# Attention: a third bank for the scores of the maxima, one bank for the work on the images behind, and that work in small steps over two images

**Trace summary.** How to read it: one execution, slowest core, us unless ns; L and a number is a source line. 1 busy time by engine, 2 the same in 40 slices (tenths; PEclk the granted TensorE clock), 3 DMA queues, 4 the chain that set the end, 5 groups by cost and what they waited for, 6 DMA issues and landing times. The chain is left out here.

```text
span 2075.2 us, 33837 instructions
## 1 busy us (share of the span) xinstructions
PE 1869.8 (90%) x12215; PEld 1299.7 (63%) x12215; DVE 1295.3 (62%) x4064; ACT 986.5 (48%) x1714; POOL 835.5 (40%) x1169
## 2 busy tenths in 40 slices
PE   6999999968999999999999933999999999999996
PEld 3667776652444444444444422888888898889985
DVE  3565666638878877888888656454555555555553
ACT  1455544433556555556556612454445544454430
POOL 2455555553333333333333302344445444444421
PEclk9999999977999999999999976999999999999997
DMA  2266666673454454445444213242333333332356
GB/s 67 92 214 216 215 212 209 203 263 104 113 146 133 122 136 122 133 113 144 133 124 132 74 41 112 33 90 42 84 67 71 65 62 69 67 89 42 46 159 213
DMA packets 181694, 247.40 MB, mean 119 GB/s; under 512 B 29197, under 2 KB 144406, under 8 KB 175383
## 3 DMA queue, kind: packets, MB, share of 16 engines
q1 hardware_dynamic: 155604, 210.74, 33.2%
q0 software_dynamic: 24576, 33.57, 9.9%
q10 hardware_dynamic: 1348, 0.93, 0.1%
HBM read 127.20 MB, written 117.44 MB: 118 GB/s over the span
## 5 line engine op out<-in xcount | busy, mean ns | idle before, releaser
L1076 DVE CUSTOM_DVE_ANT_0 sums_seen<-s_ps,future 128x512 bf16<-128x512 f32 (+3 forms) x1024 | 446.5, 485 | 113.6 <-PE s_ps L906 111.0
L1054 ACT ACTIVATE prob<-s_ps 128x512 f32<-128x512 f32 x640 | 363.0, 599 | 292.5 <-PE s_ps L922 287.8
L1218 POOL TENSOR_SCALAR_AFFINE_SELECT prob<-prob 128x256 f32<-128x256 f32 (+1 forms) x640 | 231.7, 363 | 452.8 <-ACT prob L1054 442.8
L1447 PE MATMUL out_ps<-w_part,h_part 128*128 128x256 f32 x3072 | 365.7, 280 | 10.9 <-DVE out_part L1592 10.9
L1431 PE MATMUL h_ps<-exT_part,w_part 128*128 128x512 f32 x1536 | 363.4, 396 | 7.0 <-DVE exT_part L1547 7.0
L1447 PEld LDWEIGHTS out_ps<-w_part,h_part 128*128 128x128 f32 x3072 | 358.1, 189 | 12.5 <-DVE out_part L1592 12.5
L1391 POOL DMA_INDIRECT acc<-out,rows x128 | 201.9, 1577 | 404.5 <-DVE out L1595 394.5
L1431 PEld LDWEIGHTS h_ps<-exT_part,w_part 128*128 128x128 f32 x1536 | 289.5, 190 | 69.8 <-DVE exT_part L1547 7.6
L1492 ACT ACTIVATE h_raw<-h_ps,b 128x512 f32<-128x512 f32 x256 | 176.3, 688 | 311.2 <-issue 202.2
L906 PE MATMUL s_ps<-k_stack,q_stack 96*128 96x512 bf16 (+3 forms) x1024 | 261.4, 318 | 61.4 <-DVE mx L1076 47.3
L1571 DVE TENSOR_TENSOR h_part<-h_raw,h_part 128x512 fp32r<-128x512 f32 x256 | 177.2, 692 | 197.7 <-ACT h_part L1492 197.7
(11 more groups left out here) (182 smaller groups left out, 2304.4 us busy)
## 6 DMA issues: line engine op xcount, KB each, us to landing
qk_dram<-qk_parts SPq DMA_DIRECT2D x64, 384.0 KB, 3.4
q_stack<-qk_dram SPq DMA_DIRECT2D x32, 768.0 KB, 6.3
k_stack<-qk_dram SPq DMA_DIRECT2D x32, 768.0 KB, 8.8
qk_dram<-qk_parts SPq DMA_DIRECT2D x64, 256.0 KB, 3.4
v_dram<-v_out SPq DMA_DIRECT2D x16, 1024.0 KB, 5.8
v<-v_dram SPq DMA_DIRECT2D x16, 1024.0 KB, 5.7
w_raw<-in_W SPq DMA_DIRECT2D x16, 1024.0 KB, 5.9
x_in<-in_x SPq DMA_DIRECT2D x16, 512.0 KB, 6.8
```

What stands on the lines that cost most here:

```text
L1054: nc.scalar.activation(prob[:, j % SLOTS, f, :], s2_ps[:, (j * FILLS + f) % 2, :], ACT.Exp, scale=DK ** -0.5).then_inc(s.e_done, 1)
L1076: last = nc.vector.tensor_tensor_reduce(spare[2 * x + n][:, 0:size], s1_ps[:, x, col:col + size], keep.future[:, N - size:N], 1.0, MASKED, ...
L1218: nc.gpsimd.affine_select(out=block, in_=block, compare_op=ALU.is_ge, fill=0.0, base=0, pattern=[[0, len(cols)], [1, P]][2 - len(block.sha ...
L1447: mm = pe.matmul(out_ps[:, i % 2, 0:C], h1[g % 2][a][:, f, i * P:(i + 1) * P], w2[c][:, f, :], start=(f == 0 and j == 0), stop=(f == FB - ...
```

**Timings so far.**

- median of three executions: 2073.59 us
- profiled execution, its own time: 2076.89 us
- its span in the profile: 2075.2 us
- TensorE matmuls (PE) busy: 1869.8 us, 90%
- weight loads (PEld) busy: 1299.7 us, 63%
- VectorE (DVE) busy: 1295.3 us, 62%
- ScalarE (ACT) busy: 986.5 us, 48%
- GpSimd (POOL) busy: 835.5 us, 40%
- L1076, maxima of the scores, on DVE: 446.5 us busy; 113.6 us idle before it
- L1054, exponential, on ACT: 363.0 us busy; 292.5 us idle before it
- L906, scores of the maxima, on PE: 261.4 us busy; 61.4 us idle before it

**Reference program.**

```python
def _L1_attn_ref(x, w_qkv, b_qkv, w_out, b_out):
    ...
    scores = jnp.einsum('bhqd,bhkd->bhqk', q, k) * scale
    causal = jnp.tril(jnp.ones((T, T), dtype=bool))
    scores = jnp.where(causal, scores, -jnp.inf)
    attn_w = jax.nn.softmax(scores, axis=-1)
    attn = jnp.einsum('bhqk,bhkd->bhqd', attn_w, v)
    attn = attn.transpose(0, 2, 1, 3).reshape(B, T, C)
    return attn @ w_out + b_out
...
t = t + _L1_attn_ref(_ln_t(t), ...)
t = t + _L1_ffn_ref(_ln_t(t), ...)      # logits = einsum('bsh,eh->bse', _ln_t(t), Wg); softmax over the experts
```

**Change tried.**

- The scores for the maxima get three banks in place of two, and VectorE's scrap tiles six in place of four. `find_max` waits for the fill three before.
- The work on images behind has one bank in place of two. The turned halves of a tensor go through it one after the other, each read by ScalarE (`aT_ready`, `u2T_ready`) before the next is written. The projection goes by quarters of the tokens, two quarters in the bank at a time.
- This work is put between the fills at named places (step, fill), in steps 3 to 7 for the image before (`b - 1`) and in steps 0 to 4 for the one before that (`b - 2`: normalisation, second transpose, gates). At the end the second part of image 14 and all of image 15 are left to do.
- The normalisation moves from VectorE to ScalarE (scale and bias; GpSimd makes the bias with two more small operations).
- The cut of the maxima into two bf16 parts moves from VectorE to GpSimd, and the tile of the maxima is doubled. The attention output of a quad is normalised by VectorE one step later, behind the first fill of a step.

The core of the diff (of `back`, `residual` and the old placing of pieces on ScalarE and VectorE the removed lines are mostly left out; they stand in the kernel above):

```diff
+    S1_BANKS = 3
+    TURN_ATTENDED, READ_ATTENDED = ((3, 2), (3, 4)), ((3, 3), (4, 0))
+    BACK = ((4, 1), (4, 4), (5, 3), (6, 0))
+    RESIDUAL = ((5, 0), (6, 1), (5, 2), (5, 4), (6, 3), (7, 1), (7, 3))
+    NORM = ((0, 1), (0, 3), (1, 0), (1, 2))
+    TURN_NORMED, READ_NORMED = ((1, 3), (2, 0)), ((1, 4), (2, 1))
+    GATE_PRODUCT, READ_GATES, TURN_GATES, EXP_GATES = (2, 2), (2, 3), (3, 0), (3, 2)
+    GATES = ((3, 1), (3, 3), (3, 4), (4, 0))
...
-        mx = m.sb("mx", [P, SQ])
+        mx = [m.sb(f"mx{i}", [P, SQ]) for i in range(2)]
...
-        spare = [m.sb(f"sums_seen{i}", [P, N], BF16) for i in range(4)]
-        s1_ps = m.psum("s1_ps", [P, 2, 512])
+        spare = [m.sb(f"sums_seen{i}", [P, N], BF16) for i in range(2 * S1_BANKS)]
+        s1_ps = m.psum("s1_ps", [P, S1_BANKS, 512])
         s2_ps = m.psum("s2_ps", [P, 2, 512])
         o_ps = m.psum("o_ps", [P, 2, 512])
-        back_ps = m.psum("back_ps", [P, 2, 512])
-        gateT_ps, gate_bank = back_ps[:, 0, 0:P], back_ps[:, 1, 0:P]
+        back_ps = m.psum("back_ps", [P, 512])
+        gateT_ps, gate_bank = back_ps[:, 0:P], back_ps[:, P:2 * P]
         gate_ps = gate_bank.rearrange("p (t e) -> p t e", e=EC)[:, :, 0:E]
-        y_ps = back_ps[:, :, :].rearrange("p a n -> p (a n)").rearrange("p (t c) -> p t c", c=C)
+        y_ps = back_ps[:, :].rearrange("p (t c) -> p t c", c=C)
...
-            def store_back(b):
+            def store_sum(b):
                 sp.wait_ge(s.t2_ready, 2 * b + 2)
                 sp.dma_start(acc_v[b], t2[:, :, :]).then_inc(s.t2_stored, 16)
+
+            def store_normed(b):
                 sp.wait_ge(s.u2_ready, b + 1)
                 sp.dma_start(u2_v[b], u2[:, :, :]).then_inc(s.u2_stored, 16)
...
-                if j == 7 and past(b, 1):
-                    store_back(b - 1)
+                if j == 7 and b >= 1:
+                    store_sum(b - 1)
+                if j == 2 and b >= 2:
+                    store_normed(b - 2)
...
-                if past(b, 1) or j * FILLS + f >= 2:
-                    pe.wait_ge(s.max_done, n - 1)
+                if n >= S1_BANKS:
+                    pe.wait_ge(s.max_done, n - S1_BANKS + 1)
...
-            def back(b, slot, piece):
...
+            def turn_attended(b, slot, k):
+                if k == 0:
                     pe.wait_ge(s.o_read, QUADS * (b + 1))
+                    if b >= 1:
+                        pe.wait_ge(s.gate_step, 4 * b - 2)
+                else:
+                    pe.wait_ge(s.aT_ready, KC * b + k)
+                for t in range(NB):
+                    mm = pe.transpose(back_ps[:, t * P:(t + 1) * P], attn[slot][:, t, k * P:(k + 1) * P], keep.ident[:, :])
+                mm.then_inc(s.aT_done, 1)
+
+            def project_back(b, t):
+                if t == 0:
+                    pe.wait_ge(s.aT_ready, KC * (b + 1))
+                if t == 2:
+                    pe.wait_ge(s.t2_ready, 2 * b + 1)
+                for k in range(KC):
+                    mm = pe.matmul(y_ps[:, t % 2, :], aT[:, k, t * P:(t + 1) * P], keep.wout[:, k, :],
+                                   start=(k == 0), stop=(k == KC - 1))
+                if t % 2:
+                    mm.then_inc(s.y_done, 1)
+
+            def turn_normed(b, k):
+                if k == 0:
+                    pe.wait_ge(s.u2_ready, b + 1)
+                else:
+                    pe.wait_ge(s.u2T_ready, KC * b + k)
+                for t in range(NB):
+                    mm = pe.transpose(back_ps[:, t * P:(t + 1) * P], u2[:, t, k * P:(k + 1) * P], keep.ident[:, :])
+                mm.then_inc(s.u2T_done, 1)
+
+            def gates(b):
+                pe.wait_ge(s.u2T_ready, KC * (b + 1))
+                for k in range(KC):
                     for t in range(NB):
+                        mm = pe.matmul(gateT_ps[t * EC:(t + 1) * EC, :], keep.wgT[:, k, :], u2T[:, k, t * P:(t + 1) * P],
+                                       start=(k == 0), stop=(k == KC - 1))
+                mm.then_inc(s.gateT_done, 1)
...
+                    if b >= 1 and (j, f) in TURN_ATTENDED:
+                        turn_attended(b - 1, 1 - slot, TURN_ATTENDED.index((j, f)))
+                    if b >= 1 and (j, f) in BACK:
+                        project_back(b - 1, BACK.index((j, f)))
+                    if b >= 2 and (j, f) in TURN_NORMED:
+                        turn_normed(b - 2, TURN_NORMED.index((j, f)))
+                    if b >= 2 and (j, f) == GATE_PRODUCT:
+                        gates(b - 2)
+                    if b >= 2 and (j, f) == TURN_GATES:
+                        turn_gates(b - 2)
...
-                if past(b, 1) and j in (3, 4, 6, 7):
-                    back(b - 1, 1 - slot, (3, 4, 6, 7).index(j))
...
+            def read_turned(b, k):
+                act.wait_ge(s.aT_done, KC * b + k + 1)
+                nc.scalar.copy(aT[:, k, :], back_ps[:, :]).then_inc(s.aT_ready, 1)
+
+            def read_normed(b, k):
+                act.wait_ge(s.u2T_done, KC * b + k + 1)
+                nc.scalar.copy(u2T[:, k, :], back_ps[:, :]).then_inc(s.u2T_ready, 1)
+
+            def read_gates(b):
+                act.wait_ge(s.gateT_done, b + 1)
+                nc.scalar.copy(gateT[:, :], gateT_ps).then_inc(s.gateT_ready, 1)
+
+            def exp_gates(b):
+                act.wait_ge(s.gate_step, 4 * b + 2)
+                nc.scalar.activation(gate[:, :, :], gate[:, :, :], ACT.Exp).then_inc(s.gate_exp, 1)
+
+            def norm(b, t):
+                if t == 0:
+                    act.wait_ge(s.rstd2_ready, b + 1)
+                    if past(b, 1):
+                        act.wait_ge(s.u2_stored, 16 * b)
+                last = nc.scalar.activation(u2[:, t, :], t2[:, t, :], ACT.Identity, bias=shift[:, t:t + 1],
+                                            scale=rstd[:, t:t + 1])
+                if t == NB - 1:
+                    last.then_inc(s.u2_ready, 1)
...
+                    if b >= 1 and (j, f) in READ_ATTENDED:
+                        read_turned(b - 1, READ_ATTENDED.index((j, f)))
+                    if b >= 2 and (j, f) in NORM:
+                        norm(b - 2, NORM.index((j, f)))
+                    if b >= 2 and (j, f) in READ_NORMED:
+                        read_normed(b - 2, READ_NORMED.index((j, f)))
+                    if b >= 2 and (j, f) == READ_GATES:
+                        read_gates(b - 2)
+                    if b >= 2 and (j, f) == EXP_GATES:
+                        exp_gates(b - 2)
...
-                link = chain(dve, s.max_step, 2, unit)
-                link(nc.vector.transpose(mxT[:, :], mx[:, :]))
-                if past(b, 1) or quad > 1:
-                    dve.wait_ge(mrow_loaded[quad % 2], ROW_LOADS * (QUADS // 2 * b + quad // 2))
-                high, low = mrow[quad % 2][:, 0, :], mrow[quad % 2][:, 1, :]
-                link(nc.vector.tensor_copy(high, mxT[:, :]))
-                nc.vector.tensor_tensor(low, mxT[:, :], high, ALU.subtract).then_inc(s.mrow_ready, 1)
+                if past(b, 1) or quad > 0:
+                    dve.wait_ge(s.mrow_ready, unit)
+                nc.vector.transpose(mxT[:, :], mx[quad % 2][:, :]).then_inc(s.max_turned, 1)
...
+            def residual(b, i):
+
+                if i < 2:
+                    half = slice(i * 2, i * 2 + 2)
+                    dve.wait_ge(s.y_done, 2 * b + i + 1)
+                    if i == 0:
+                        dve.wait_ge(s.x1b_loaded, 16 * (b + 1))
+                        if b >= 1:
+                            dve.wait_ge(s.t2_stored, 16 * b)
+                            dve.wait_ge(s.u2_ready, b)
+                    nc.vector.tensor_tensor(t2[:, half, :], y_ps, x1b[:, half, :], ALU.add)\
                         .then_inc(s.t2_ready, 1)
+                elif i < 6:
+                    t = i - 2
+                    dve.wait_ge(s.t2_ready, 2 * b + t // 2 + 1)
+                    nc.vector.bn_stats(stats[:, t, :], t2[:, t, :]).then_inc(s.t2_step, 1)
                 else:
+                    dve.wait_ge(s.t2_step, NB * (b + 1))
                     for t in range(NB):
                         last = nc.vector.bn_aggr(mv[:, t, :], stats[:, t, :])
                     last.then_inc(s.mv2_ready, 1)
-            def norm(b, f):
-
-                if f in (1, 2):
-                    if f == 1:
-                        dve.wait_ge(s.rstd2_ready, b + 1)
-                        if past(b, 1):
-                            dve.wait_ge(s.u2_stored, 16 * b)
-                    for t in range((f - 1) * 2, f * 2):
-                        last = nc.vector.tensor_scalar(u2[:, t, :], t2[:, t, :], mv[:, t, 0:1], rstd[:, t:t + 1],
-                                                       ALU.subtract, ALU.mult)
...
+                    if f == 0 and j in (1, 3) and b >= 1:
+                        normalise(b - 1, 1 - slot, QUADS - 2 + j // 2)
+                    elif f == 0 and j in (5, 7):
+                        normalise(b, slot, j // 2 - 2)
```

(124 more changed lines are left out.)

74 lines of the change are left out of this document (9 added, 65 removed).

**After the run.** Run time went down by 1.6%.

The changed kernel takes 2042.41 us (median of four, 2038.38 to 2043.69), the kernel before 2072.48 us beside it; the ratio is 0.9844 with an interval of 0.9823 to 0.9865. It is 30 us faster. The profiled execution of the changed kernel took 2042.09 us.

What follows compares the result with a forecast made beforehand. TensorE was taken to bound the kernel, loosely, where the change acts. Saving 1.5 to 2.5 us an image, say 30 us over 15 images, and adding 3 at the end: 2073.6 - 30 + 3, about 2046 us, range 2022 to 2066.

Steps and rivals of the forecast that it cites:

- the clock would give about 1 us an image: In the attention, TensorE's granted clock comes near full, for about 1 us an image more.
- 2.9 us an image of waits would go: In the attention, TensorE's idle time, nearly all behind VectorE, goes: 2.9 us of 44.3 us an image.
- handovers through one bank would cost over 1 us an image: In work behind, TensorE waits for ScalarE's copies between halves, ahead of projection and gates: 0.2 to 0.3 us at five places.
- the cutting of TensorE's pieces: Projection of 3.62 us in one piece starves VectorE and ScalarE; cutting big pieces is part of the gain.
- the 2.71 us that VectorE starved behind the projection: Behind the 3.62 us projection in one piece, VectorE starves 2.71 us, ScalarE with it, and then VectorE is late.
- VectorE needed relief: Layer norm scaling (11.7 us) and subtraction of the maxima (7.2 us) leave VectorE, about 2.1 us an image, giving it room.
- the 1.52 us wait behind that scaling: TensorE's weight load waited 1.52 us after a piece of normalisation; the stretch behind ran at clock 0.60, so stalls cost more.
- The drain: At the end, the gates of the last image but one come into the drain, adding about 3 us.

**Why the prediction was right in its time and wrong in its terms.**

The prediction was 2046 us, in a range of 2022 to 2066, and faster with a chance of 0.80; measured were 2042.41 us. It summed: 2.9 us an image of waits behind VectorE go, about 1 us more through a better clock, over 1 us comes back through handovers in the single bank, which left 1.5 to 2.5 us, taken as 30 us for 15 images, less 3 us for a longer drain. (Its 44.3 us an image before is 44.4 by its own rows; nothing hangs on that.) Measured were 43.0 us less in the attention and 9.7 us more in the drain, with 3.5 us less ahead of them and 1.8 us more behind.

**The main cause.** VectorE's work on the image behind (the sum with the residual, and the layer norm's statistics) was spread over more fills, and this kept TensorE at its full clock. In the kernel before, four fills in a row each had 0.7 us of that work beside their maxima, and the fifth 0.4 us. TensorE's weight loads were held for 0.4 to 1.1 us there, and within about 2 us of the last of them its clock fell to half, in each of the twelve images that had this work between 500 and 1100 us: the mean granted clock was 0.95 between 500 and 1100 us, and 35 of 300 windows of 2 us were below 0.9. After the change it is 1.00 and none is. With VectorE's and ScalarE's work spread, but the banks of the kernel before and TensorE's pieces whole, the kernel took 2039.14 us and no window was lowered. With the scaling and the cut of the maxima moved off VectorE as well, but the residual and the statistics left in a row, it took 2070.05 us, with 35 windows below 0.9. With everything else spread, but VectorE's residual and statistics back in five fills in a row (and the projection packed ahead of them), the clock fell to 0.95 again and the kernel took 2110.22 us.

**That the clock would give about 1 us an image** was the term most mis-sized. The mean of the 300 windows is 0.9545; over the 707 us of the stage before that is 707 x 0.0455 = 32 us, or 2 us an image. It is an estimate. TensorE was busy throughout the lowered windows but the first of each fall, so most of it should lie on the path. The trace of the stage is 43 us shorter. The 11 us that are left I can't assign from rows: the ends of matmuls are modelled, and short waits hide in their busy time. The weight loads' waits for the maxima fell from 181.8 to 77.3 us between 500 and 1100 us, but weight loads overlap matmuls, so this doesn't turn into time.

**That 2.9 us an image of waits would go** failed as a gain. The waits of matmuls for the maxima did go, from 37.1 to 3.7 us between 500 and 1100 us, but those of all kinds were 40.0 us before and 44.3 after. The new ones are mostly for ScalarE: for the copy ahead of the projection 10.2 us, between the halves of the second transpose 9.5, for exponentials 7.7.

**That handovers through one bank would cost over 1 us an image**, an estimate of 0.2 to 0.3 us at five places, was too small for the waits and too large for what the bank costs. TensorE waited for ScalarE's copies 10.2, 9.5 and 3.7 us at three places, about 0.7 us each time at the first two; that is 1.7 us an image. But two banks there in place of one, with two for the maxima in both cases, gave only 5.8 us, 0.4 us an image, and left the wait ahead of the projection at 11.8 us. That wait comes from cutting TensorE's work: with both halves of a transpose behind one fill and the four quarters of the projection behind another it went, and the kernel got 13 us faster. The prediction took the cutting of TensorE's pieces for a part of the gain, from the 2.71 us that VectorE starved behind the projection. VectorE could afford that wait. With two banks for the maxima and two for the images behind, the small steps of TensorE are a part of the change that costs; with three and one it wasn't run.

**That VectorE needed relief** was right in direction. Moving the scaling of the layer norm and the cut of the maxima alone, in the kernel before, gave 6 us (2070.05 against 2076.27 beside it); moving them back, in the changed kernel, cost 13 us (2053.49) and brought the lowered clock back in 13 of 300 windows, in each of the four falls at the second transpose, which waited 1.2 us for the later scaling and then 0.7 us for a copy. But the prediction read the 1.52 us wait behind that scaling as the stall that brings the clock down, and this step failed. The wait began at 652.02 us, while the window from 652 to 654 us already has a clock of 0.53 and TensorE busy 2.00 of 2 us: it lies in the slow stretch, not ahead of it. With the scaling away from VectorE, in the kernel before, the clock fell in just as many windows, 35 of 300, at the statistics.

**The third bank** had no term of its own. Alone it is worth 16 us (2058.25 us without it), and 9 us when the bank that it takes from the images behind is counted against it, both with TensorE's pieces cut. Without it and with whole pieces the kernel was as fast (2039.14 us).

**The drain** grew by 9.7 us where 3 were predicted. The prediction counted the gates of image 14; their scaling and transpose come in too, ahead of the last attention output, and the work of the last image goes in halves through one bank. The clock is low there (0.77 from 1150 to 1188 us), but so it was before (0.81 from 1200 to 1225 us).

That the total came within 4 us was luck in part: the clock gave twice what was predicted, the attention 13 us more, and this made up for waits that stayed and for a drain 7 us longer than predicted.

The Trainium skill says of the clock (TensorE: Matmul & The Clock Gate, "What's actually happening") that the array runs at 1.2 or 2.4 GHz by how busy it was recently. The windows agree: 0.50 and 1.00 are the levels that they show, and TensorE was busy 0.89 and 1.29 of 2 us ahead of a fall.

The same page ("A second HAM failure mode: psum-queue depth-cycling") tells of a kernel in which frequent short idles between groups of matmuls made the clock go up and down. This kernel is a second such case: before the change the longest single wait of its matmuls between 500 and 1100 us was 0.8 us, and the clock fell about once an image.

The Trainium skill's page on PSUM (PSUM — Partial Sum Buffer, "Specifications (TRN2)") gives 8 banks a partition. The kernel uses 3, 2, 2 and 1, so the third bank had to be taken from somewhere, and the price of taking it from the images behind was measured here as 5.8 us.

**What to carry to other kernels.**

Look at the granted clock in windows of about 2 us before weighing waits: a mean of 0.95 over 707 us was about 32 us here. Then look at what TensorE waited for just ahead of each fall. Spread an engine's side work so that no run of neighbouring fills takes it longer than TensorE needs for them: here such a run of short waits cost the clock, not the waits alone. Cut the pieces of the engine that is late, and be wary of cutting TensorE's: a cut that hands over to another engine added a wait here, and joined again, with two banks for the maxima, its pieces gave 13 us back.

**What the runs showed of the hardware that was not expected.**

- The clock fell without any long idle time. In the kernel before TensorE's weight loads waited 0.4 to 1.1 us at one fill after the other (its matmuls at most 0.8 us), and then it ran about 4 us at half clock while it was busy nearly all the time. With the scaling back on VectorE two waits of 1.17 and 0.73 us, 2.3 us apart, stood ahead of a fall.
- As many microseconds of waits of the matmuls, spread over the image, left the clock at 1.00: 44.3 us in 600 after the change, against 40.0 us in 600 at a mean of 0.95 before.
- One 3.6 us piece on TensorE, for which VectorE and ScalarE starve, didn't lower TensorE's clock in any of 300 windows.
- The same scaling of 128x256 took 0.59 us on ScalarE and 0.41 on VectorE, and was still better placed on ScalarE, which had the room.
